# Attention groups of the next chunk behind the even units of dense work

**Profile.** One profiled execution on the slowest core, in us unless ns is written; L12 is line 12 of the kernel. 1 busy time (PEld: TensorE's weight loads), 2 busy tenths in 40 slices (PEclk: granted clock), 3 DMA queues, 4 the chain that ended last, 5 costly groups with the idle time before them and its releaser, 6 DMA issues.

```text
span 3832.1 us, 80643 instructions; the slowest of 8 cores (3821.3 to 3832.1 us)
## 1 busy us (share of the span) xinstructions
PE 3550.9 (93%) x26492; PEld 1741.8 (45%) x26492; DVE 2218.0 (58%) x3417; ACT 2311.6 (60%) x5481; POOL 996.6 (26%) x1174
## 2 busy tenths in 40 slices
PE   5956797999999999999999999999999999999898
PEld 3423443445444454445444454445444454444343
DVE  5576564446753667537653667538664567537752
ACT  4954266754787547855687547855687547854130
POOL 2114222142203502043213412034112512034212
PEclk8557898999999999999999999999999999999999
DMA  9689869663335433363334533363334524353445
GB/s 270 180 232 177 153 155 172 149 222 108 132 123 183 160 127 118 121 226 105 132 123 161 187 111 122 128 212 124 131 118 145 202 96 138 126 199 105 143 146 201
DMA packets 98559, 590.38 MB, mean 154 GB/s; under 512 B 11120, under 2 KB 11120, under 8 KB 47984
## 3 DMA queue, kind: packets, MB, share of 16 engines
q1 hardware_dynamic: 79632, 499.22, 38.9%
q0 software_dynamic: 18528, 86.00, 11.0%
HBM read 593.56 MB, written 58.72 MB: 170 GB/s over the span
## 4 chain that ended last, share of the span: by engine, by line
PE 77%; DVE 8%; DMA 7%; issue 4%; ACT 3%; POOL 1%; DVEq 0%; ACTq 0%; SPq 0%; POOLq 0%
PE ps L665 12%; PE ps L648 12%; PE ps L496 11%; PE ps L533 10%; PE ps L298 6%; PE ps L315 6%; PE ps L568 5%; PE ps L355 3%; PE ps L616 3%; PE ps L511 3%; PE ps L635 2%; PE ps L281 2%; DMA w<-tmp 2%; DMA ring<-wb 2%; ACT E L730 1%
## 5 line engine op out<-in xcount | busy, mean ns | idle before, releaser
L730 ACT ACTIVATE E<-ps,mcols 128x512 bf16<-128x512 f32 x2048 | 1377.9, 685 | 470.3 <-PE ps L315 455.9
L533 PE MATMUL ps<-ring,H 128*128 128x512 fp8e4 x2048 | 484.0, 390 | 30.1 <-DMA ring<-w 16.3
L496 PE MATMUL ps<-xqT,ring 128*128 128x512 bf16 x2048 | 456.2, 384 | 28.3 <-DVE tmp L1089 13.8
L648 PE MATMUL ps<-H,ring 128*128 128x512 bf16 x2048 | 464.0, 379 | 0.0
L665 PE MATMUL ps<-ring,H 128*128 128x512 bf16 x2048 | 460.5, 379 | 0.0
L298 PE MATMUL ps<-qpk 64*128 64x512 bf16 x2048 | 404.7, 406 | 24.6 <-DVE V L1053 15.2
L730 ACT ACTIVATION_READ_ACCUMULATOR E<-ps,mcols 128x1 f32 x2048 | 415.2, 203 | 0.0
L315 PEld LDWEIGHTS ps<-V,E 128*128 128x128 bf16 x8192 | 291.2, 101 | 253.5 <-issue 251.8
L315 PE MATMUL ps<-V,E 128*128 128x64 bf16 x8192 | 363.0, 199 | 15.8 <-DVE raw L950 14.5
L1642 POOL TENSOR_TENSOR tmp<-tmp 128x512 f32<-128x512 f32 x248 | 315.6, 1273 | 127.0 <-ACT tmp L858 113.9
L1553 DVE TENSOR_TENSOR H<-tmp 128x512 bf16<-128x512 f32 x256 | 176.3, 689 | 284.9 <-ACT tmp L919 284.8
(11 more groups left out here) (207 smaller groups left out, 4566.2 us busy)
## 6 DMA issues: line engine op xcount, KB each, us to landing
ring<-wb SPq DMA_DIRECT2D x334, 1024.0 KB, 5.2
ring<-w SPq DMA_DIRECT2D x192, 512.0 KB, 3.3
wb<-wc POOLq DMA_DIRECT2D x30, 1024.0 KB, 24.0
H<-wl SPq DMA_DIRECT2D x12, 2048.0 KB, 21.3
out<-xA POOLq DMA_DIRECT2D x32, 512.0 KB, 4.7
xA<-x POOLq DMA_DIRECT2D x28, 512.0 KB, 5.6
x<-wl SPq DMA_DIRECT2D x5, 2048.0 KB, 19.1
xA<-wl SPq DMA_DIRECT2D x5, 2048.0 KB, 16.6
```

The costliest lines, as they stand in the source:

```text
L496: i = e.matmul(ps[:], ring8[w % RING][:, k * 512 + j * 128:k * 512 + j * 128 + 128], xqT[:, k * 512:(k + 1) * 512], start=(k == 0), stop=( ...
L533: ins = e.matmul(pss[i][:], hqT[p][:, fb * 256 + i * 128:fb * 256 + i * 128 + 128], ring8[w % RING][:, (fb % 8) * 512:(fb % 8) * 512 + 512 ...
L648: ins = e.matmul(ps[:], ring[w % RING][:, (fb % 4) * 1024 + k * 128: (fb % 4) * 1024 + k * 128 + 128], ymT[:, k * 512:(k + 1) * 512], star ...
L730: e.activation(out=E[:, es + 512 * a:es + 512 * a + 512], in_=Sps[2 * (s % 2) + a][:], func=AF.Exp, scale=1.0 / 32.0, bias=mcols[:, 2 * pr ...
```

**Starting point.**

- time, median of 3 runs: 3833.43 us
- profiled execution, its own time: 3833.73 us
- span of the profiled core (slowest of 8): 3832.1 us
- spans of the cores: 3821.3 to 3832.1 us
- PE busy: 3550.9 us, 93%
- ACT busy: 2311.6 us, 60%
- DVE busy: 2218.0 us, 58%
- POOL busy: 996.6 us, 26%
- PE's share of the chain that ended last: 77%
- DVE's and ACT's share of that chain: 8% and 3%
- mean granted clock of the cores: 0.952 to 0.954

**Task.**

```python
xn = _layernorm(x)
x = x + _L0_attn_ref(xn, ...) + _L0_ffn_ref(xn, ...)
xn = _layernorm(x)
x = x + _L1_attn_ref(xn, ...) + _L1_ffn_ref(xn, ...)

# L0 attention: q, k and v are one projection
q = einsum('bse,oe->bso', x, wq) + bq
qh = kh = vh = q.reshape(HEADS, b, s, hd)
attn = softmax(einsum('hbqd,hbkd->hbqk', qh, kh) / sqrt(emb))
out = einsum('hbqk,hbkd->hbqd', attn, vh)       # then @ wu.T + bu
# L0 ffn: two linear layers with 8-bit activations and ternary weights, gelu between
# L1 attn: k, v, r = mixes of a token and the one before it, @ Wk, Wv, Wr
#   a = ew * a + exp(k) * v;  b = ew * b + exp(k);  wkv = a / b
#   x = x + sigmoid(r) * wkv @ Wo;  yn = layernorm(x)
#   x + sigmoid(yn @ Wfr) * (relu(mix(yn) @ Wfk) ** 2 @ Wfv)
# L1 ffn: round(x / scale) @ ternary.T + bias
```

**Modification.** Before, a group stands behind each odd unit from 9 on, and one more behind unit 36. After, a group stands behind each even unit from 10 on, so that unit 36 has two. The groups, their order and their number (67) stay. Group 0 moves from unit 9 to 10, group 8 from 25 to 26, group 12 from 33 to 34, group 13 from 35 to 36, group 14 stays at 36, group 15 moves from 37 to 38, group 16 from 39 to 40, and the last, 66, from 139 to 140. The groups of chunk 0 don't use this list.

```diff
     for u in range(144):
         lo = steps[-1].stop if steps else 0
-        now = (0 if u < 8 else u % 2) + more.get(u, 0)
+        now = (0 if u < 10 else 1 - u % 2) + more.get(u, 0)
         steps.append(range(lo, min(NGRP, lo + now)))
```

**After the run.** Slower: a run takes 1.4% more time than it did.

The change made the kernel slower: 3882.81 and 3886.09 us in two executions, against 3831.80 to 3833.43 us for the kernel before, a ratio of 1.0135 with a 95% interval of 1.0106 to 1.0165. That is 52 us on 3833. In two further executions the cores of one die (half of the chip: cores 0 to 3, or 4 to 7) had a granted clock of 0.83 to 0.86, and such executions are left out of the ratios. The profiled execution took 3886.09 us, with cores from 3874.3 to 3884.5 us.

A forecast was written before the change was run, and what follows sets the result against it. TensorE, busy for 93% of the span, was taken to bound the kernel, with only waits able to change. Costs of 20 + 13 + 7 + 5 less gains of 12 + 3 gave +30 us: 3862 us, 3830 to 3888 for 8 times in 10.

The forecast's parts named there:

- The copy behind the mixes: VectorE, unit 26: the first quarter's copy runs behind the first mixes; TensorE waits 2.8 us, 20 us in seven chunks.
- The wait for the last rwkv: TensorE ahead of Wo: ScalarE's logarithm stands behind exponentials starting some 2 us later; 1.8 us a chunk, 13 us.
- The copy of the attention's second quarter: VectorE: its wait of 14.5 us stays, as the copy stands behind two more scans; about 1 us a chunk more, 7 us.
- The second layer norm's transposes: TensorE: the second transposes lose the group that covered their evacuation; 0.7 us a chunk, 5 us.
- group 0's wait for V: TensorE, seven chunks: one unit of 1.73 us now covers most of each wait, 15.2 us in all; gain 12 us.
- 3 us at the mixes: TensorE at the second mixes: one more group fills the wait; a smaller gain of 3 us.
- four named waits: Costs on TensorE: first quarter's copy 20 us, last rwkv 13, second quarter's copy 7, second layer norm's transposes 5.

**Why the prediction was right in sign and too small in size.**

The prediction was 3862 us, slower by 30 us within 3830 to 3888. The time was 3883 to 3886 us, inside the range and on the forecast side, but the loss was 52 us, 1.7 times the forecast.

**The main cause.** A group is a piece of the next chunk's attention: scores and values on TensorE, four exponentials on ScalarE between them. No work was added. TensorE, busy for 93% of the span, waits 46 us longer, and some 9 us come from stretches at half clock. The largest new wait is for the first layer norm's rows, which ScalarE writes and TensorE then transposes: 26.7 us in place of 2.0, at units 20 and 34 of seven chunks. The rows stand behind a group's exponentials, in the kernel before too; but this group now comes one unit later, and TensorE has one group less to do ahead of the transposes. With the rows moved one unit earlier on ScalarE and nothing else, the wait fell to 14.3 us and the ratio from 1.0135 to 1.0102; with two groups put back by a unit it fell to about 2 us and the ratio to 1.0100. The second is the copy of the first finished quarter of the attention, for which the next group's values wait; on VectorE it now runs behind the mixes, 11 us of work: with just its group and the next moved that way in the kernel before, the ratio was 1.0061, and with the copy put ahead of the mixes in the changed kernel it was 1.0094 in place of 1.0135. The rest lies in the later units: with only the groups from unit 37 on moved, the ratio was 1.0072. These parts are not additive: with both repairs at once the ratio was still 1.0085. About 9 us of the kernel with two groups put back stay unexplained.

**The copy behind the mixes, forecast at 2.8 us a chunk and 20 us.** Right. The wait was 2.67 us in most chunks and 17.7 us in all. What was left out is the clock behind it: in one chunk the next 16 matmuls took 5.30 us in place of 3.62.

**The wait for the last rwkv, the input of the product Wo, forecast at +13 us, as its logarithm on ScalarE would stand behind later exponentials.** Half of the reason holds, and the size was 9.8 us. In one chunk the wait rose from 1.54 to 3.16 us. The logarithm started 0.1 us behind its data before and 0.9 us behind it after, with exponentials between; the other 0.8 us is TensorE, which comes to Wo earlier against the same chain of work, as a group less stands ahead of it.

**The copy of the attention's second quarter, forecast to stay and to cost 7 us more.** Wrong. That wait, 14.5 us, went. In its place TensorE waits 1.9 us a chunk for the bank of the seventh of the k, v and r products (16.7 us in place of 7.9 for such banks). The net is 6 us won, not 7 lost.

**The second layer norm's transposes, +5 us, as they lose the group that covered their evacuation.** Right, 5.1 us. That TensorE's wait of 7.6 us for the tanh on ScalarE would vanish was not forecast.

**The gains, 12 us at group 0's wait for V and 3 us at the mixes.** Right at V, 10.4 us. At the mixes 4.2 us were won, but the doubled group at unit 36 was read only as filling: the second of two groups in a row waits for the exponentials of the first, 0.84 and three times 0.30 us in one chunk where 0.30 us stood before. That is about 10 of the 14.6 us by which waits at scores rose in all.

**What failed.** The step that said the sum of the costs is four named waits. It left out the first layer norm's rows on ScalarE, 24.7 us, the waits at scores, 14.6 us, and the clock, about 9 us. The forecast looked at VectorE's order at unit 26 and at ScalarE's order ahead of Wo, but not at units 19 and 33, where the same reading gives the wait: 2.7 us of exponentials still to run and 2.4 us of rows, against the 3.5 us of two units. That the time still fell inside the range was in part luck: the second quarter's copy and the banks behind it came out 13 us better than forecast and the tanh 7.6 us better. Without these two the time would have been about 3904 us, outside the range (an estimate from the sums above).

**What to carry to other kernels.**

When pieces of filler work move by one place in a schedule that several engines share, list for every engine what stood next to them before and what stands there after, and price each place where an instruction that TensorE needs comes behind the filler, also where the order on that engine is the same as before: here the largest wait came at such a place, as the filler came later. Count as well what the waiting engine has left to do ahead of the wait: the same late group made no wait for the rows when one more group still stood there. Do not add up repairs: an earlier copy delayed the mixes behind it, and so gave back part of what it won.

**What the runs showed of the hardware.**

TensorE's granted clock fell to half after some waits and not after others of the same length. Behind a wait of 3.16 us for rwkv in one chunk of the changed kernel, eight matmuls took 3.57 us in place of 1.89 on core 2, with these windows (us; busy time of PE, PEld, DVE, ACT, POOL; PEclk, the granted clock; DMA share; GB/s):

```profile
1520.00:1525.00 5.00, 5.00 (x40) 2.26 (x39) 2.69 (x3) 4.28 (x13) 1.98 (x3) 1.00 0.48 161
1525.00:1530.00 5.00, 1.84 (x8) 0.59 (x7) 2.70 (x4) 3.13 (x8) 0.12 (x1) 0.80 0.71 244
1530.00:1535.00 5.00, 5.00 (x29) 1.91 (x28) 0.69 (x1) 0.61 (x2) 0.00 (x0) 0.51 0.04 18
```

In the next chunk of core 5 the same wait, again 3.16 us, was followed by eight matmuls in 1.89 us, the length at full clock:

```profile
1971.64 1.89 PE L616 MATMUL ps<-ring,H 128*128 128x512 bf16 x8 [3.16 <-DVE H L1253]
```

Time at half clock in the middle stretch, mean of eight cores, ranged from 12 us (two groups put back) over 20 us (before) and 38 us (the change) to 45 us (the rows one unit earlier): up to 16 us of a kernel's time that no list of waits shows. The Trainium skill, TensorE: Matmul & The Clock Gate, section What's actually happening, says that the array's clock is gated at two levels by how busy the engine has been recently; the windows here agree on the two levels, at 1.00 and about 0.5. What decides between two equal waits was not tested.
